# Clearing of the first scatter planes issued from SyncE's queue, and the selection mask made per group of token tiles

**Profiler page.** How to read it: one execution, slowest core, us unless ns; L and a number is a source line. 1 busy time by engine, 2 the same in 40 slices (tenths; PEclk the granted TensorE clock), 3 DMA queues, 4 the chain that set the end, 5 groups by cost and what they waited for, 6 DMA issues and landing times.

```text
span 596.8 us, 14692 instructions
## 1 busy us (share of the span) xinstructions
PE 365.1 (61%) x5808; PEld 271.1 (45%) x5812; DVE 322.3 (54%) x999; ACT 208.0 (35%) x543; POOL 238.0 (40%) x215
## 2 busy tenths in 40 slices
PE   0300763579999900256899999807755599999300
PEld 0300721466657600234688887707523476756300
DVE  6200299343455509915377776466697245454357
ACT  4300761111322300586475767119731012222100
POOL 7000232766788630003222234100507667887600
PEclk9999985557999955567799999855875559999855
DMA  6997930010001049930011112264200010010097
GB/s 202 368 290 249 342 95 4 9 14 7 7 8 9 7 171 405 410 141 1 3 36 35 35 42 47 53 228 142 54 18 13 4 13 7 9 8 6 7 411 288
DMA packets 48585, 62.64 MB, mean 105 GB/s; under 512 B 21572, under 2 KB 36119, under 8 KB 46030
## 3 DMA queue, kind: packets, MB, share of 16 engines
q1 hardware_dynamic: 31715, 43.47, 21.2%
q10 hardware_dynamic: 4547, 17.04, 8.3%
q0 software_dynamic: 12288, 1.70, 2.9%
HBM read 39.53 MB, written 31.46 MB: 119 GB/s over the span
## 4 chain that ended last, share of the span: by engine, by line
PE 50%; DVE 23%; issue 9%; DMA 7%; ACT 5%; ACTq 4%; SPq 1%; POOL 1%; POOLq 0%; DVEq 0%
PE bank L696 7%; PE bank L744 7%; PE upper L830 5%; DVE X L923 4%; PE bank L683 4%; ACTq L286 4%; PE upper L753 4%; PE upper L683 3%; DMA Cb<-planes_d 3%; DVE Eb L1012 3%; ACT A L484 3%; DVE bn L928 2%; DVE Cb L985 2%; PE bank L846 2%; PE bank L815 2%
## 5 line engine op out<-in xcount | busy, mean ns | idle before, releaser
L428 POOL DMA_INDIRECT planes_d<-Bb,put_i x64 | 101.8, 1591 | 41.6 <-issue 20.0
L650 PE MATMUL bank<-ident,A 128*128 128x128 f32 x96 | 23.3, 423 | 120.7 <-ACT A L484 63.4
L442 POOL DMA_INDIRECT A<-rows_d,tok_i x64 | 68.6, 1071 | 51.9 <-DVE put_i L1036 33.0
L456 POOL TENSOR_TENSOR Bb<-Cb,chm 128x576 f32<-128x576 f32 x32 | 36.9, 1184 | 122.8 <-PE upper L875 68.2
L650 PEld LDWEIGHTS bank<-ident,A 128*128 128x128 f32 x96 | 18.9, 227 | 123.7 <-issue 73.3
L409 POOL TENSOR_TENSOR Bb<-Eb,st 128x512 f32<-128x512 f32 x8 | 8.3, 1042 | 106.5 <-DVE st L973 106.5
L1081 DVE TENSOR_SCALAR Bb<-upper,A 64x128 f32<-64x128 f32 x128 | 44.5, 347 | 5.4 <-PE upper L753 4.2
L1069 DVE TENSOR_TENSOR Cb<-Cb,upper 88x512 f32<-88x512 f32 x24 | 16.4, 683 | 43.3 <-ACT Cb L540 35.2
L744 PEld LDWEIGHTS bank<-ring,w1s 128*88 128x88 f32 x256 | 32.2, 183 | 10.1 <-issue 9.8
L753 PE MATMUL upper<-w2s,ring 88*64 88x128 f32 x256 | 30.7, 321 | 9.5 <-issue 7.1
L744 PE MATMUL bank<-ring,w3s 128*88 128x64 f32 x256 | 34.6, 264 | 0.0
(11 more groups left out here) (162 smaller groups left out, 849.8 us busy)
## 6 DMA issues: line engine op xcount, KB each, us to landing
planes_d<-zeros ACTq DMA_DIRECT2D x4, 2048.0 KB, 36.5
planes_d<-zeros SPq DMA_DIRECT2D x4, 2048.0 KB, 21.1
rows_d<-A SPq DMA_DIRECT2D x8, 512.0 KB, 4.1
A<-planes_d SPq DMA_DIRECT2D x4, 1024.0 KB, 5.8
PL<-planes_d SPq DMA_DIRECT2D x4, 1024.0 KB, 9.9
Bb<-planes_d SPq DMA_DIRECT2D x4, 1024.0 KB, 13.6
Cb<-planes_d SPq DMA_DIRECT2D x4, 1024.0 KB, 18.2
w1s<-in_w1T ACTq DMA_DIRECT2D x1, 2816.0 KB
```

The costliest lines, as they stand in the source:

```text
L428: pool.indirect_dma_start(out=planes_d[f], in_=Y[:, s, :], in_offset=None, out_offset=bass.IndirectOffsetOnAxis(ap=put_i[:, s:s + 1], axis=0),
L442: pool.indirect_dma_start(out=GAT[:, t % RING, :], out_offset=None, in_=rows_d, in_offset=bass.IndirectOffsetOnAxis(ap=tok_i[:, t:t + 1], ...
L456: pool.tensor_tensor(out=VX[:, :, :, c, :].rearrange("p q h f -> p (q h) f"), in0=VN.rearrange("p q h f -> p (q h) f"), in1=chm[:, c:c + 1 ...
L650: ins = pe.transpose(bank[g % 2][:, (i % 4) * P:(i % 4 + 1) * P], A[:, i, :], ident[:, :])
```

**Timings so far.**

| what | value |
|---|---|
| time, median of 3 runs | 594.44 us (591.15 to 595.02) |
| the profiled execution: its own time | 599.05 us |
| the profiled execution: its span | 596.8 us |
| busy PE / VectorE / ScalarE / GpSimd | 61% / 54% / 35% / 40% of the span |
| chain that ended last | PE 50%, VectorE 23%, issue 9%, DMA 7%, ScalarE 5%, ScalarE's queue 4% |
| clears from ScalarE's queue, issue to landing | 36.5 us median of 4 |
| clears of the second planes, SyncE's queue, issue to landing | 21.1 us median of 4 |
| first gather of the first layer starts | 99.24 us |
| first add into the planes starts | 123.40 us |
| fourth quarter's table done, first layer | about 108.2 us |

**Reference program.**

```python
def ffn(x, gate_w, gate_b, w1, w2, w3, ws1, ws2, ws3):      # 64 experts, top 6, capacity 64
    xf = x.reshape(-1, 128)                                 # 4096 tokens of 128
    scores = softmax(xf @ gate_w.T)
    _, idx = top_k(scores + gate_b, 6)
    weights = take_along_axis(scores, idx, axis=1)
    flat_e = idx.reshape(-1)
    order = argsort(flat_e)                                 # places in an expert's list go by token
    se = flat_e[order]
    starts = cumsum(bincount(flat_e)) - bincount(flat_e)
    pos = arange(T * 6) - starts[se]
    tok = order // 6
    xb = zeros((64, 64, 128)).at[se, pos].set(xf[tok], mode="drop")
    h = silu(einsum("ecd,eid->eci", xb, w1)) * einsum("ecd,eid->eci", xb, w3)
    yb = einsum("eci,edi->ecd", h, w2)
    y = zeros_like(xf).at[tok].add(yb[se, min(pos, 63)] * weights[order] * (pos < 64))
    return y + silu(xf @ ws1.T) * (xf @ ws3.T) @ ws2.T

x = x + 0.5 * ffn(layernorm(x))
x = x + linear_attention(layernorm(x))
x = x + 0.5 * ffn(layernorm(x))                             # the same weights again
```

**Change tried.** The four clears of the first planes leave ScalarE's stream and are issued by SyncE after its stores of rows and scores. The mask is made at the end of `top`, once for each group of 8 tiles and for all 64 experts, in place of once for each quarter of the experts and for all tiles; it moves to another part of a buffer, and the four scans, tables and slots follow in another order.

```diff
--- before.py
+++ after.py
@@ -138,7 +138,7 @@
         BI = Cb[:, 0:NI * (NE + 2)].rearrange("p (i e) -> p i e", i=NI)
         RP = Cb[:, NI * (NE + 2):2 * NI * (NE + 2)].rearrange("p (i e) -> p i e", i=NI)
         EX = Eb[:, :].rearrange("p (i e) -> p i e", i=NI)
-        M = Eb[:, 0:NE * NI // 2].bitcast(BF16).rearrange("p (e i) -> p e i", e=NE)
+        M = Bb[:, NI * NE + 2 * CAP * HE // 2:2 * NI * NE].bitcast(BF16).rearrange("p (e i) -> p e i", e=NE)
         CUM = Eb[:, NE * NI // 2:NE * NI].bitcast(BF16).rearrange("p (e i) -> p e i", e=NE)
         LE = top8[:, :, :].rearrange("p a b -> p (a b)").rearrange("p (s i) -> p s i", i=NI)
         XBT = [ring[:, k * P:(k + 1) * P] for k in range(2)]
@@ -309,6 +309,9 @@
                 for g in range(NG):
                     sp.wait_ge(scores_ready, NG * f + g + 1)
                     sp.dma_start(rows_blk[:, GI * g:GI * g + GI, D:RWD], SC[:, GI * g:GI * g + GI, :]).then_inc(scores_out, 16)
+                if f == 0:
+                    sp.wait_ge(zero_set, 1)
+                    clear_planes(sp, 0)
 
                 for k in range(2):
                     sp.wait_ge(added[k], 16 * (NS // 2) * (f + 1))
@@ -486,10 +489,8 @@
                     ins.then_inc(normed[j], 1)
 
                 def loads():
-                    act.wait_ge(zero_set, 1)
                     for dst, src in ((w1s, w1T), (w3s, w3T), (w2s, w2T)):
                         act.dma_start(dst[:, :, :], src).then_inc(w_in, 16)
-                    clear_planes(act, 0)
 
                 for j in range(NG + 1):
                     if j < NG:
@@ -983,7 +984,9 @@
                     then(dve.memset(top8[:, tiles, TOPK + 1:TOPK + 2], -2e30))
                     for i in range(GI * g, GI * g + GI):
                         ins = dve.match_replace(RP[:, i, :], top8[:, i, :], BI[:, i, :], -3e30)
-                    return ins
+                    then(ins)
+                    return dve.tensor_tensor(M[:, :, tiles], RP[:, tiles, 0:NE].rearrange("p i e -> p e i"),
+                                             BI[:, tiles, 0:NE].rearrange("p i e -> p e i"), ALU.not_equal)
 
                 dve.memset(BI[:, :, NE:NE + 1], -1e30)
                 dve.memset(BI[:, :, NE + 1:NE + 2], -2e30)
@@ -1007,10 +1010,6 @@
                     then(dve.tensor_copy(seg[:, :], Bb[:, o + 2 * P:o + 2 * P + HE * NI]))
                     dve.sem_inc(cast_done, 1)
 
-                def mask(h):
-                    ex = slice(HE * h, HE * h + HE)
-                    return dve.tensor_tensor(M[:, ex, :].rearrange("p e i -> p i e"), RP[:, :, ex], BI[:, :, ex], ALU.not_equal)
-
                 def scan(h):
                     ex = slice(HE * h, HE * h + HE)
                     dve.tensor_tensor_scan(CUM[:, ex, :].rearrange("p e i -> p (e i)"), seg[:, :],
@@ -1036,19 +1035,15 @@
                     dve.scalar_tensor_tensor(put_i[:, ss], sl[:, 1, ss], 4.0, plane0[:, ss], ALU.mult, ALU.add)\
                         .then_inc(tokens_ready, 1)
 
-                then(mask(0))
                 scan(0)
-                then(mask(1))
+                scan(1)
                 table(0)
-                scan(1)
-                then(mask(2))
                 slots(0)
+                scan(2)
                 table(1)
-                scan(2)
-                then(mask(3))
+                scan(3)
                 slots(1)
                 table(2)
-                scan(3)
                 slots(2)
                 table(3)
                 slots(3)
```

**After the run.** Run time went down by 6.2%.

The changed kernel takes 557.43 us (median of 4 runs, 555.65 to 558.57) against 594.73 us (median of 4 runs, 591.15 to 596.20) for the kernel before: ratio 0.9378, 95% interval 0.9329 to 0.9428, or 37 us less. The prediction was 556 us, 548 to 567.

A forecast was written before the change was run, and what follows sets the result against it. The prediction took ScalarE's instruction stream, held issuing clears, to bound the first layer. Its sum was 594.4 - 41.5 + 5 - 2 = about 556 us, range 548 to 567.

The forecast's parts named there:

- Up to 41.5 us fall away: First layer: without the clears ScalarE goes on at about 21 us, so up to 41.5 us of idle time go.
- The stores of rows give back 3 to 5 us: First layer: ScalarE's first DR copy, reachable at 45 us, waits for rows landing at about 50; 3 to 5 us lost.
- 1 us for slower gathers: First layer: the clears run beside the gathers from about 55 to 80 us; 1 us allowed for slowing them.
- The clears are done about when the first add wants them: First layer: moved clears run from about 55 to 80 us, ending about when the first add needs them.
- The feared loss of 40 us: Rival: clears delay gathers and first add, 40 us lost; strided masks cost 6 us per layer; about 601 us, slower chance 0.02.
- The masks bring 1 us per layer, 2 in all: Both layers: masks near 0.68 us instead of 2.37, partly hidden by waits for look-ups; 1 us saved per layer.
- The clock may fall at another moment, some us either way: TensorE's clock may fall at another moment, worth some us either way; not in the sum.

**Why the prediction was right.**

**Main cause.** ScalarE's own instruction stream was held by the issue of the clears. In the kernel before it sat in the issue of three clears of 2 MB for 20.74 and 23.00 us, made its next copy at 62.32 us, and TensorE, VectorE and GpSimd had nothing to do meanwhile. With the clears on SyncE's queue the same copy comes at 20.51 us, 41.8 us earlier. With that move alone and the old masks the kernel took 556.29 us against 595.48 of the kernel before on the same chip (ratio 0.9342, 0.9307 to 0.9378); the whole change beside it took 557.36 (0.9368, 0.9336 to 0.9400). All of the measured gain is the move of the clears.

**ScalarE was held by the issue, and the bytes have a price of their own.** With the clears left at their old place in ScalarE's stream, but in 64 KB pieces from DRAM in place of 2 KB ones from SBUF, each was issued in 0.6 us, ScalarE went on at 20.51 us and 23 us were saved (ratio 0.9615) with all 8.4 MB still moving early. The other 14 us of the 37 come only when the bytes go behind the stores of rows: with the large early clears the rows landed at 75.4 us, in the changed kernel at 56.3. In the kernel before they landed at 69.9 us, which cost nothing while ScalarE was held until 62.32 and came to its DR copy at 86.38. Piece size and source were changed together, and early clears in 2 KB pieces on an engine without compute were not run. The Trainium skill, page "Trainium Kernel Development and Optimization", section "Key Constraints", says that DMAs issued by SyncE, ScalarE and GpSimd all run on the same 16 DMA engines, and that issuing from several engines only saves the sequencer's issue time. The trace agrees, and shows how much that issue time can be: 43.7 us in the issue of three clears, with 41.5 us of idle time for an engine that had compute to do.

**"Up to 41.5 us fall away": right.** It was 41.8 us at ScalarE's next copy.

**"The stores of rows give back 3 to 5 us": right in kind, a little small, and its date was wrong.** The prediction had the rows in DRAM at about 50 us, 5 us after ScalarE asks for them: its first copy for the look-ups (`DR`) goes into the buffer out of which the rows are stored. That copy waited for them until 56.35 us, 11.61 us of idle time. With one of the three weight loads issued behind the stores the wait was gone and the first transpose of expert rows came at 64.49 us in place of 70.34, so the give-back was 5.85 us. The step that failed is the date: the stores were to go well as soon as the 8.6 MB of weights were in, but they stood in SyncE's issue until 48.8 us, only 4.6 us earlier than before. The trace has no landing time for the weights, so whether these came late or the stores ran slowly behind them stays open.

**"1 us for slower gathers": at most that.** The clears now run beside the gathers, but from the first gather to the first transpose of expert rows it took 9.33 us in place of 10.10, and from there to the first add 14.64 us in place of 14.06. With the clears moved and the old masks the latter was 14.08 and 13.36 us, so no cost can be put down to the gathers.

**"The clears are done about when the first add wants them": right, with nothing to spare.** The prediction had them running from about 55 to 80 us. They were issued from 57.2 us, and the DMA engines, busy from then on, fell quiet at about 83.5 us; the first add started at 84.98. In that profile the add waited 4.05 us, last for VectorE. In a second profile of the same kernel it started at 84.86 us after 3.85 us of idle time, and there the clears came last. With one weight load issued between the stores and the clears it waited 10.70 us for the clears. The feared loss of 40 us, by clears that hold back every gather, did not come: the first gather started at 61.01 us against 99.24. (That rival's sum also does not give its 601 us: 594.4 - 41.5 + 40 + 2 x 6 is 605.)

**"The masks bring 1 us per layer, 2 in all": wrong twice, with no effect on the sum that could be seen.** A new mask takes 1.12 us, not the 0.68 us of a plain operation of that size; the old one took 2.37. Where nothing else hid them, with the clears back on ScalarE's queue, the new masks were worth 5.3 us (ratio 0.9911, 0.9881 to 0.9942), more than twice the estimate. Together with the moved clears they were worth nothing that could be measured (0.9368 against 0.9342). In the first layer VectorE's saved time became a wait for the same stores of rows: its idle time before the first slots is 7.23 us with the new masks and 3.53 us with the old ones, and the step starts at 58.59 and 58.46 us. The 1.3 us by which the second layer's head was shorter were more than lost in the expert steps of the first layer, which took 2.2 us longer in that pair of profiles, in which the clock rose 2.4 us later after the first transpose of expert rows (next paragraph); the form of the mask does not set that stage.

**"The clock may fall at another moment, some us either way": it did, and there was no loss that the profiles show.** In the changed kernel the granted clock fell to 0.50 (1.2 GHz) at about 46 us, with TensorE idle since 43.6, and in the kernel before at about 88 us, with TensorE idle since 85.4. It rose to 1.00 (2.4 GHz) 33.5 and 32.9 us after the first transpose of expert rows, so both kernels ran the tables and the first expert steps at the low clock. Over seven profiles of five kernels this distance was 28.1 to 33.5 us, and the time from that transpose to the first addition of the planes was 111.2 to 114.8 us in the same order. The difference of 3 us between two executions of one kernel went with it. Why the rise comes sooner in one execution is not shown.

**The ledger.** To the first transpose of expert rows: 41.8 us by ScalarE's freedom, 3.1 us more of the earlier masks and of the head of the layer (64.49 us, the run without the wait, against 109.34, less 41.8), and 5.85 us back for the rows: 39.0 us, which is what the two traces show (109.34 to 70.34). At the start of the second layer it is 38.6 us. By the medians the whole is 37.3 us, where 38.4 was predicted. That the sum came so close is in part luck: the give-back of the stores was larger than the term for it, the masks did not bring their 2 us, and the moment of the clock's rise goes with some us either way.

**What to carry to other kernels.**

Look for rows of an engine's queue stream with a long time in them: a DMA with many small pieces can hold the engine that issues it (here 2 MB in 2 KB pieces held it for up to 20.7 us), so bulk transfers that nothing waits for soon belong on an engine without compute, behind the stores that someone does wait for. When such a hold is gone, ask at once which transfer is waited for next; here it was 2 MB of 512-byte stores behind 8.6 MB of weights, and to issue 2.8 MB of those later brought another 1.4%, until the first add waited for the clears. A transfer that lands late but in time for a slow reader, like the rows at 69.9 us in the kernel before, becomes the limit when the reader is freed. A cheaper operation ahead of a wait only makes the wait longer.

**What the runs showed of the hardware.**

- A clear of 2 MB in 2 KB pieces was issued in 0.58 us when it came first, behind the weights; the next three held the issuing stream for 20.74, 16.30 and 6.67 us. One in 64 KB pieces out of DRAM took 0.6 us at the same points. Piece size and source were not told apart. The weights, three DMAs of 2.8 MB, went in 0.39, 0.43 and 0.69 us.
- In this kernel the small stores fared badly beside large transfers. The 512 KB stores of rows (512-byte pieces) in the first layer took, from issue to landing, 34.4 us in the median in the changed kernel, 40.8 with the clears in 2 KB pieces behind the weights, 53.6 with the clears in 64 KB pieces, and 16.6 with one weight load taken away; in the second layer, with no such transfers, 3.4. The Trainium skill, page "DMA: Bandwidth & Descriptors", section "Queues, rings and completion order", says that each DMA engine takes turns between the queues that have work for it, a packet at a time. That fits the order of these four, but no run separates the size of the packets from the number of bytes.
- To take 2.8 MB away from beside the stores freed SyncE's last store of rows 17.9 us earlier (30.9 against 48.8), though 2.88 MB at the 363 GB/s of that time (16.6 to 36.6 us) are only 7.9 us. The load that was moved is the one with 88 partitions. In the changed kernel the DMA engines were no longer all busy while the stores were still held:

```profile
36.00:40.00 4.00, 2.06 (x6) 0.52 (x4) 3.85 (x29) 3.97 (x15) 2.23 (x3) 1.00 0.77 162
40.00:44.00 4.00, 3.62 (x8) 1.13 (x8) 3.86 (x28) 2.29 (x5) 1.59 (x2) 1.00 0.82 183
44.00:48.60 4.60, 0.00 (x0) 0.00 (x0) 4.28 (x26) 0.74 (x2) 0.00 (x0) 0.70 0.53 110
```

  (DMA share and GB/s are the last two columns.) The Trainium skill, same page, section "Why a DMA increments its semaphore by 16 and not by 1", says that a transfer goes to the largest number of engines, at most 16, that divides the outer dimension of both its sides. That would be 11 for 88 on both, an estimate, or 0.69 of the 16 engines, and the three shares above come to 0.70 weighted by time, which would fit it. No run here tried another split, so this is argued and not shown.
- A 128 x 512 comparison with bf16 output took 2.37 us where each output lay 64 bytes from the last, and 1.12 us where 8 neighbours of 2 bytes lay together, though the float32 inputs were 264 bytes apart. The Trainium skill, page "SBUF — State Buffer", section "Specifications (TRN2)", gives 16-byte lines that want at least two hits each for full bandwidth; 8 bf16 are one such line, and the trace agrees in direction; no run changed the output alone.
